# More unread TensorE products at the rests of a fused patch-embedding, attention and expert kernel

## What was changed

`spin` itself stays as it is. In the list, 66 such products stand at 23 places instead of 29 at 9. Most of the new places lie in the work on the first pairs, six in that on pairs 8 to 13, and two at the beginning of the expert stage. A call that names a tile writes that tile's bank and first waits until the tile's reader is done.

```diff
--- before.py
+++ after.py
@@ -1010,17 +1010,18 @@
                                              ws[old % WEIGHTS][:, F + c * D:F + (c + 1) * D], start=(c == 0), stop=(c == FC - 1))
                     last.then_inc(b_dn, 1)
 
-            spin(5); tokens(0); tokens(1); turn_biases(); spin(5); embed(0); tokens(2); spin(5); embed(1); tokens(3)
-            turn_x(0); tokens(4); key_query(0); embed(2); embed(3); take_high(0); spin(3); embed(4); tokens(5)
-            turn_x(1); value(0); key_query(1); turn_x(2); value(1); embed(5); take_high(1); tokens(6); key_query(2)
-            maxima(0, 0); spin(2); turn_x(3); maxima(0, 1); take_high(2); value(2); maxima(0, 2); spin(3)
-            maxima(0, 3); key_query(3); maxima(0, 4); turn_x(4); embed(6); take_high(3); maxima(0, 5); value(3)
-            tokens(7); maxima(1, 0); key_query(4); maxima(1, 1); turn_x(5); turn_max(0); maxima(1, 2); take_high(4)
-            maxima(1, 3); key_query(5); maxima(1, 4); take_high(5); maxima(1, 5); spin(2); score(0, 0); maxima(2, 0)
-            turn_max(1); score(0, 1); maxima(2, 1); embed(7); turn_x(6); maxima(2, 2); score(0, 2); tokens(8)
-            score(0, 3); maxima(2, 3); value(4); score(0, 4); maxima(2, 4); score(0, 5); weigh(0, 0); maxima(2, 5)
-            key_query(6); maxima(3, 0); tokens(9); take_high(6); maxima(3, 1); weigh(0, 1); score(1, 0); maxima(3, 2)
-            embed(8); score(1, 1); maxima(3, 3); score(1, 2); maxima(3, 4); turn_max(2); score(1, 3); turn_context(0)
+            spin(6); tokens(0); tokens(1); turn_biases(); spin(6); embed(0); tokens(2); spin(6); embed(1); tokens(3)
+            spin(2); turn_x(0); tokens(4); key_query(0); spin(2); embed(2); embed(3); take_high(0); spin(3); embed(4)
+            tokens(5); turn_x(1); value(0); key_query(1); turn_x(2); value(1); embed(5); take_high(1); tokens(6)
+            key_query(2); maxima(0, 0); spin(3); turn_x(3); maxima(0, 1); take_high(2); value(2); maxima(0, 2)
+            spin(3); maxima(0, 3); key_query(3); maxima(0, 4); turn_x(4); embed(6); take_high(3); maxima(0, 5)
+            value(3); tokens(7); maxima(1, 0); key_query(4); maxima(1, 1); turn_x(5); turn_max(0); maxima(1, 2)
+            take_high(4); spin(1); maxima(1, 3); key_query(5); maxima(1, 4); spin(1); take_high(5); maxima(1, 5)
+            spin(6); score(0, 0); maxima(2, 0); turn_max(1); score(0, 1); maxima(2, 1); embed(7); turn_x(6)
+            maxima(2, 2); score(0, 2); tokens(8); score(0, 3); maxima(2, 3); value(4); score(0, 4); maxima(2, 4)
+            spin(1); score(0, 5); weigh(0, 0); maxima(2, 5); key_query(6); maxima(3, 0); tokens(9); take_high(6)
+            maxima(3, 1); weigh(0, 1); score(1, 0); maxima(3, 2); embed(8); score(1, 1); maxima(3, 3)
+            spin(1, 'av1', 0); score(1, 2); spin(1, 'av1', 0); maxima(3, 4); turn_max(2); score(1, 3); turn_context(0)
             weigh(1, 0); maxima(3, 5); score(1, 4); embed(9); turn_c(0); maxima(4, 0); score(1, 5); turn_max(3)
             maxima(4, 1); score(2, 0); weigh(1, 1); score(2, 1); maxima(4, 2); value(5); score(2, 2); maxima(4, 3)
             project(0); score(2, 3); turn_context(1); score(2, 4); weigh(2, 0); score(2, 5); maxima(4, 4); turn_x(7)
@@ -1044,32 +1045,33 @@
             weigh(7, 1); score(8, 2); turn_max(9); turn_context(7); score(8, 3); weigh(8, 0); maxima(10, 1)
             score(8, 4); turn_c(7); count(4); maxima(10, 2); score(8, 5); turn_x(12); embed(13); maxima(10, 3)
             score(9, 0); weigh(8, 1); maxima(10, 4); key_query(12); turn_context(8); project(7); take_high(12)
-            turn_c(8); turn_x2(5); maxima(10, 5); score(9, 1); spin(2, 'av1', 8); maxima(11, 0); score(9, 2)
-            turn_max(10); route(5); maxima(11, 1); score(9, 3); project(8); score(9, 4); tokens(14); score(9, 5)
-            maxima(11, 2); weigh(9, 0); score(10, 0); maxima(11, 3); count(5); score(10, 1); maxima(11, 4); value(11)
-            score(10, 2); weigh(9, 1); maxima(11, 5); turn_x2(6); embed(14); score(10, 3); value(12); turn_context(9)
-            turn_x(13); score(10, 4); route(6); maxima(12, 0); turn_c(9); turn_max(11); key_query(13); maxima(12, 1)
-            project(9); maxima(12, 2); count(6); take_high(13); turn_x2(7); tokens(15); score(10, 5); maxima(12, 3)
-            weigh(10, 0); score(11, 0); maxima(12, 4); turn_x(14); weigh(10, 1); score(11, 1); turn_context(10)
-            score(11, 2); embed(15); route(7); score(11, 3); turn_c(10); maxima(12, 5); key_query(14); maxima(13, 0)
-            project(10); take_high(14); turn_x2(8); maxima(13, 1); weigh(11, 0); score(11, 4); count(7); turn_max(12)
-            maxima(13, 2); route(8); score(11, 5); maxima(13, 3); weigh(11, 1); maxima(13, 4); score(12, 0); value(13)
-            maxima(13, 5); turn_x(15); score(12, 1); turn_x2(9); turn_context(11); key_query(15); maxima(14, 0)
-            turn_c(11); count(8); take_high(15); maxima(14, 1); project(11); turn_max(13); maxima(14, 2); score(12, 2)
-            route(9); maxima(14, 3); score(12, 3); weigh(12, 0); score(12, 4); value(14); maxima(14, 4); value(15)
-            score(12, 5); maxima(14, 5); turn_x2(10); score(13, 0); weigh(12, 1); score(13, 1); maxima(15, 0)
+            spin(2, 'xtr', 12); turn_c(8); turn_x2(5); maxima(10, 5); score(9, 1); spin(2, 'av1', 8); maxima(11, 0)
+            score(9, 2); turn_max(10); route(5); maxima(11, 1); score(9, 3); project(8); score(9, 4); tokens(14)
+            score(9, 5); maxima(11, 2); weigh(9, 0); score(10, 0); spin(2, 'o', 8); maxima(11, 3); count(5)
+            score(10, 1); maxima(11, 4); value(11); score(10, 2); weigh(9, 1); maxima(11, 5); turn_x2(6); embed(14)
+            score(10, 3); value(12); turn_context(9); turn_x(13); score(10, 4); route(6); maxima(12, 0); turn_c(9)
+            turn_max(11); key_query(13); maxima(12, 1); project(9); maxima(12, 2); count(6); take_high(13); turn_x2(7)
+            tokens(15); score(10, 5); maxima(12, 3); weigh(10, 0); score(11, 0); maxima(12, 4); turn_x(14)
+            weigh(10, 1); score(11, 1); turn_context(10); score(11, 2); embed(15); route(7); score(11, 3); turn_c(10)
+            maxima(12, 5); key_query(14); maxima(13, 0); project(10); take_high(14); turn_x2(8); spin(3, 'av1', 10)
+            maxima(13, 1); weigh(11, 0); score(11, 4); count(7); turn_max(12); maxima(13, 2); route(8); score(11, 5)
+            maxima(13, 3); weigh(11, 1); maxima(13, 4); spin(2, 'rank', 7); score(12, 0); value(13); maxima(13, 5)
+            turn_x(15); score(12, 1); turn_x2(9); turn_context(11); key_query(15); maxima(14, 0); turn_c(11); count(8)
+            take_high(15); maxima(14, 1); project(11); turn_max(13); maxima(14, 2); score(12, 2); route(9)
+            maxima(14, 3); score(12, 3); weigh(12, 0); score(12, 4); value(14); maxima(14, 4); value(15); score(12, 5)
+            spin(4, 'av0', 12); maxima(14, 5); turn_x2(10); score(13, 0); weigh(12, 1); score(13, 1); maxima(15, 0)
             count(9); turn_max(14); score(13, 2); turn_context(12); route(10); score(13, 3); maxima(15, 1)
             weigh(13, 0); score(13, 4); maxima(15, 2); turn_x2(11); count(10); score(13, 5); maxima(15, 3); route(11)
             score(14, 0); weigh(13, 1); score(14, 1); maxima(15, 4); count(11); score(14, 2); maxima(15, 5)
             turn_c(12); score(14, 3); turn_max(15); turn_context(13); score(14, 4); weigh(14, 0); score(14, 5)
             project(12); turn_c(13); score(15, 0); weigh(14, 1); score(15, 1); project(13); score(15, 2)
             turn_context(14); score(15, 3); weigh(15, 0); score(15, 4); turn_c(14); score(15, 5); spin(2, 'cntr', 13)
-            weigh(15, 1); turn_context(15); project(14); step_b(0, -1, -2); turn_c(15); step_b(-1, 0, -1); turn_x2(12)
-            project(15); step_b(1, -1, 0); step_b(2, 1, -1); route(12); step_b(3, 2, 1); step_b(4, 3, 2)
-            step_b(5, 4, 3); turn_x2(13); step_b(6, 5, 4); step_b(7, 6, 5); count(12); turn_x2(14); step_b(8, 7, 6)
-            route(13); step_b(9, 8, 7); route(14); step_b(10, 9, 8); turn_x2(15); count(13); step_b(11, 10, 9)
-            step_b(12, 11, 10); route(15); step_b(13, 12, 11); count(14); step_b(14, 13, 12); step_b(15, 14, 13)
-            count(15)
+            weigh(15, 1); spin(1, 'cntr', 13); turn_context(15); project(14); step_b(0, -1, -2); spin(6, 'cntr', 14)
+            turn_c(15); step_b(-1, 0, -1); turn_x2(12); project(15); step_b(1, -1, 0); step_b(2, 1, -1); route(12)
+            step_b(3, 2, 1); step_b(4, 3, 2); step_b(5, 4, 3); turn_x2(13); step_b(6, 5, 4); step_b(7, 6, 5)
+            count(12); turn_x2(14); step_b(8, 7, 6); route(13); step_b(9, 8, 7); route(14); step_b(10, 9, 8)
+            turn_x2(15); count(13); step_b(11, 10, 9); step_b(12, 11, 10); route(15); step_b(13, 12, 11); count(14)
+            step_b(14, 13, 12); step_b(15, 14, 13); count(15)
 
             for t in range(15, GRID + 1):
                 step_b(t + 1, t, t - 1)
```

## The program it belongs to

```python
# patches of 16 x 16, noisy linear layers, gate, projection, position code
g = _noisy_linear(x, W1_w, W1_b, W1_sw, W1_sb, eps_in1, eps_out1)
h = g * jnp.tanh(jax.nn.softplus(g)) * _noisy_linear(x, W2_w, ...)
h = _pos_encoding(h @ W3_w.T + W3_b)
h = jnp.concatenate([h, txt], axis=1)                 # (32, 192, 128)
# attention on the normalized rows: 8 heads of 16, softmax, projection, layer norm
h = h + _L0_attn_ref(_layernorm(h), W_q, W_k, W_v, W_o, ln_gamma, ln_beta)
# 8 experts of width 512, each token weighs its two best ones
logits = xf @ router_w
gate_vals, idx = jax.lax.top_k(logits, 2)
for e in range(E):
    y = _layernorm(xf + relu(xf @ w1[e] + b1[e]) @ w2[e] + b2[e], gamma[e], beta[e])
    out = out + sum_over_k(where(idx == e, softmax(gate_vals), 0))[:, None] * y
h = h + out
```

## Where the time went without the edit

| | |
|---|---|
| time, median of 3 runs | 516.33 us (515.53 to 516.73) |
| profiled execution, its own time | 514.19 us |
| span of its profile | 512.5 us |
| mean granted TensorE clock, share of full speed | 0.98 |
| TensorE matmul busy | 463.9 us, 91% |
| TensorE weight load busy | 360.2 us, 70% |
| VectorE busy | 419.0 us, 82% |
| ScalarE busy | 362.1 us, 71% |
| GpSimd busy | 306.3 us, 60% |

### One profiled run, no edit

How to read it: one execution, slowest core, us unless ns; L and a number is a source line. 1 busy time by engine, 2 the same in 40 slices (tenths; PEclk the granted TensorE clock), 3 DMA queues, 4 the chain that set the end, 5 groups by cost and what they waited for, 6 DMA issues and landing times.

```text
span 512.5 us, 15204 instructions
## 1 busy us (share of the span) xinstructions
PE 463.9 (91%) x4498; PEld 360.2 (70%) x4498; DVE 419.0 (82%) x1711; ACT 362.1 (71%) x834; POOL 306.3 (60%) x447
## 2 busy tenths in 40 slices
PE   3789788999999998979896999999999999999784
PEld 3665355667656666646564899999989999999641
DVE  5898777889988989988786987798999888888675
ACT  5477557879777958677764878677667787777472
POOL 2363110346687788887777976777777775545510
PEclk9999798999989999999899999999999999999989
DMA  5469832065452532426215746759878888884598
GB/s 155 117 195 286 264 105 60 4 184 164 125 175 66 171 99 75 126 89 182 65 57 184 248 142 189 215 152 279 250 222 263 234 268 238 246 233 151 187 334 256
DMA packets 73395, 90.39 MB, mean 176 GB/s; under 512 B 9070, under 2 KB 57105, under 8 KB 73314
## 3 DMA queue, kind: packets, MB, share of 16 engines
q1 hardware_dynamic: 52466, 66.43, 44.8%
q0 software_dynamic: 6416, 12.93, 7.2%
q10 hardware_dynamic: 14432, 10.06, 6.3%
HBM read 63.25 MB, written 30.79 MB: 184 GB/s over the span
## 4 chain that ended last, share of the span: by engine, by line
PE 49%; POOL 12%; issue 11%; DVE 11%; ACT 4%; DMA 3%; SPq 1%; ACTq 1%; POOLq 0%; DVEq 0%
PE sbk L997 13%; POOL sorted_d L1725 7%; PE avb L1009 7%; PE mbk L1009 6%; PE avb L912 3%; PE mbk L870 3%; PE sbk L897 3%; PE sbk L837 3%; DMA stk<-expert_d 3%; PE avb L915 2%; DVE mx L1216 2%; PE mbk L987 2%; PE gen L941 1%; PE mbk L924 1%; PE gen L818 1%
## 5 line engine op out<-in xcount | busy, mean ns | idle before, releaser
L1725 POOL DMA_INDIRECT sorted_d<-pay,slot x96 | 95.2, 992 | 34.2 <-issue 25.8
L1216 DVE TENSOR_REDUCE mx<-mbk 128x4 f32<-128x768 f32 x96 | 91.4, 952 | 22.4 <-PE mbk L870 21.7
L657 ACT ACTIVATE pexs<-sbk 128x768 f32<-128x768 f32 x96 | 77.7, 810 | 26.9 <-PE sbk L897 26.1
L1739 POOL DMA_INDIRECT expert_d<-pexs,dest x70 | 69.9, 998 | 38.2 <-issue 18.4
L997 PE MATMUL sbk<-pexs 128*128 128x256 f32 (+1 forms) x224 | 50.5, 368 | 0.0
L705 ACT ACTIVATE pexs<-sbk,xins 128x256 f32<-128x256 f32 (+1 forms) x112 | 44.4, 460 | 8.6 <-issue 4.4
L997 PE MATMUL sbk<-pexs,stk 128*128 128x256 f32 (+1 forms) x224 | 48.1, 358 | 0.3 <-ACT pexs L705 0.2
L705 ACT ACTIVATE pexs<-sbk,w12s 128x256 f32<-128x256 f32 (+1 forms) x112 | 42.6, 450 | 8.0 <-PE sbk L997 6.5
L1739 POOL DMA_INDIRECT expert_d<-xT,dest x33 | 32.8, 994 | 19.4 <-DVE xT L1519 10.8
L870 PE MATMUL mbk<-stk 48*64 48x192 f16 (+1 forms) x512 | 33.9, 255 | 8.8 <-DVE mx L1216 8.2
L997 PEld LDWEIGHTS sbk<-pexs 128*128 128x128 f32 x224 | 39.0, 191 | 3.8
(11 more groups left out here) (278 smaller groups left out, 1212.7 us busy)
## 6 DMA issues: line engine op xcount, KB each, us to landing
stk<-pack_d SPq DMA_DIRECT2D x28, 512.0 KB
pexs<-pack_d SPq DMA_DIRECT2D x28, 512.0 KB, 4.7
stack_d<-kqs ACTq DMA_DIRECT2D x48, 192.0 KB
stk<-stack_d SPq DMA_DIRECT2D x64, 144.0 KB, 2.9
xn<-sorted_d SPq DMA_DIRECT2D x47, 132.0 KB
pack_d<-in_w SPq DMA_DIRECT2D x16, 256.0 KB
xins<-in_xp SPq DMA_DIRECT2D x16, 128.0 KB, 4.0
hs<-in_txt SPq DMA_DIRECT2D x16, 128.0 KB, 3.8
```

The source lines that it names most:

```text
L657: act.activation(pex[p % 2][m][:, :, :], sbk[:, :, 0:COLS], ACT.Exp, scale=0.25).then_inc(a_pex, 1)
L1216: dve.tensor_reduce(dst, mbk[:, :, 0:COLS].rearrange("p h (c s) -> p h c s", c=2), AX.X, ALU.max).then_inc(d_mx, 1)
L1725: pool.indirect_dma_start(sorted_d[:, :], bass.IndirectOffsetOnAxis(ap=slot[p % 6][:, 2 * k + w:2 * k + w + 1], axis=0), pay[p % 6][:, k, ...
L1739: pool.indirect_dma_start(expert_d[:, :], bass.IndirectOffsetOnAxis(ap=dest[fin % DESTS][:, k:k + 1], axis=0), ye[fin % RESULTS][:, k, :], ...
```

## Forecast, written ahead of the run

TensorE was taken as busy for 91% of the span, with 49% of the last chain. Gains of 1.7 and 0.5 us less 0.5 us of overruns gave 1.7 us, from 516.3 to 514.6 us, range 511.4 to 517.6 us.

## Timing with the edit

Run time stayed within half a per cent, down by 0.35%.

| | before | after |
|---|---|---|
| median, first comparison | 515.61 us (20 runs) | 513.84 us (20 runs) |
| ratio, 95% interval | | 0.9965 (0.9948 to 0.9982) |
| profiled execution, its own time | 514.19 us | 517.41 us |
| span of its profile | 512.5 us | 515.7 us |
| TensorE matmul busy | 463.9 us, 91% | 472.9 us, 92% |

The changed kernel is faster by 0.35% (0.18 to 0.52%), 1.8 us of median. The forecast was 514.6 us. Runs over 1.5% above the fastest of their kernel, four of all that follow, count as slow and are left out of every ratio, mean and slope. The two profiled executions stand the other way round: that of before lies 1.4 us under its median, that of after is the slowest of its 20 runs. So the two traces show where the clock falls and what waits, but their difference in length isn't that of the kernels.

A forecast was written before the change was run, and what follows sets the result against it.

The forecast's parts named there:

- A product costs at most 0.36 us and most fit into rests: Across the list: two products took 0.71 us; all 37 would be 13 us on the chain, most stand at rests.
- the overruns, booked at 0.5 us: Across the list: products that overrun their rests of 0.3 to 1.3 us lose 0.5 us together.
- The rest ahead of the first score costs nothing and filling it is the largest term, 1.7 us: First score: four more products add 1.4 us to a 1.95 us rest; two thirds of the dip behind it gained.
- What a microsecond of lower clock costs: At 59 to 65 us, where the chain is all TensorE, the first dip costs some 2.5 us.
- How much lower clock goes away: Two thirds of the first dip, 1.7 us gained, and 0.5 us from dips at 79 to 82 and 140 to 150 us.
- Between 164 and 278 us a filled rest gives little because the chain goes through GpSimd: Between 164 and 278 us: chain mostly through GpSimd, so a dip filled there gives little; no size given.
- Falls that move and products that delay at half clock, the way to a slower kernel: Along the chain: rests of 1 us remain, dips move, new products delay half-clock steps; 517.8 us; slower has chance 0.20.

The follow-up runs named there:

- two later comparisons: Unedited changed kernel rerun beside the kernel before, once on each of two chips: ratios 0.9930 and 0.9932, mean times 513.7 and 513.4 us.
- third profile of the changed kernel: Profile of the unedited changed kernel run on the second chip beside the kernel before: ratio 0.9932, mean time 513.4 us.

## Afterwards

### Why the prediction was right, and which steps of it were not

The prediction said faster, 514.6 us, 1.7 us less; the kernel took 513.84 us, 1.8 us less, in the first comparison and 3.4 to 3.8 us less by the means of two later comparisons. The main cause is that TensorE spends less time at its lower clock of 1.2 GHz: 12.8 us a run instead of 27.0 us, over 23 runs of the changed kernel and 63 of the one before, worked out from the mean granted clock of each run. (The changed kernel's 20 runs of the first comparison had 16.8 us; the clock of before isn't on record there.) A run gives back 0.24 us for each microsecond of that, by 164 runs; 14.2 x 0.24 is 3.4 us, as much as the smaller of the measured differences. With every product taken out the lower clock was 32.4 us and the time 517.8 us, against 517.1 us for the kernel before; that rise of time is within its noise. A longer wait for data could lengthen a run and let the clock fall as well, so the slope alone isn't proof. But where the wait is left out the clock itself shows a price: from the first score to the first `weigh`, the same steps of the changed kernel took 9.80 us with 6.8 us at the lower clock and 8.67 us with 3.4 us. And four products added at one rest took 9.5 us of lower clock and 2.9 us of time away.

**A product costs at most 0.36 us and most fit into rests: right.** Six took 1.60 us, 0.27 us each, and a rest of 1.59 us was left behind them. Of the overruns, booked at 0.5 us, the traces show this much: with six products instead of five ahead of the first `tokens` step, that step starts at 12.78 us instead of 12.44 us, and the next steps run 0.5 us late up to 29 us. Part of that is chance: the next `tokens` step starts at 18.43 to 18.45 us in four traces with six products there, and at 17.42 to 18.03 us in three that have five and begin as the kernel before.

**The rest ahead of the first score costs nothing and filling it is the largest term, 1.7 us: right in sign, and the gain in size as a mean; the fall behind it is only part of it.** Two products stood at this rest near 57 us, and six stand there now. With only these four products added to the kernel before, the time fell by 0.55% (0.21 to 0.90%), 2.9 us of mean. The picture behind the term was right only in part. I expected that two thirds of the fall of the clock at 58 us, 4.5 of 6.8 us, would go. With six products at the rest it lasted 3.4 us in three traces and 6.8 to 6.9 us in three, 5.1 us in the mean, and with two it lasted 6.8 and 10.2 us. That is some 3.4 us less, while the four products took 9.5 us of lower clock from a run; where the others went isn't shown. In the first profile of the changed kernel the fall lasted as long as before, and because the rest was filled and the fall came later, it lay wholly in work: the eight products of `tokens` took 2.08 us instead of 1.86 us. The rest itself isn't fixed either. With the same two products ahead of it, it was 1.95 us in one execution and 3.07 us in another, in programs that are the same up to there.

**What a microsecond of lower clock costs: right for the first fall, too high for a whole run.** I took 2.5 us for the first fall, whose length was 6.8 us (0.81 and 0.51 in two windows of 5 us), so 0.37 us for each. Between two traces of the changed kernel it is 0.33 us there (1.1 us for 3.4 us), and between two programs that are the same up to there 0.44 us (0.9 us for 2.0 us). Over whole runs it is 0.24 us. Other falls may lie where TensorE waits or where another engine sets the time, which would make them cheaper; that wasn't split up. The Trainium skill, in "TensorE: Matmul & The Clock Gate", section "Terms", gives a penalty of half the throttled time at half rate; by that figure 14.2 us would be an estimated 7.1 us. The means show about half of it, 3.4 to 3.8 us, and they decide.

**How much lower clock goes away: too low.** Two thirds of the first fall and a share of two others were some 6 us; it was 14.2 us. The two errors of size work against each other, 2.2 us of gain forecast and 3.4 us found. That the forecast of 1.7 us met the 1.8 us of the first comparison so closely is in part luck; the later comparisons have twice as much. I had read the falls of one trace as the kernel's own. They are one draw: in traces of the changed kernel the falls between 75 and 300 us stand at 84 and 271 us in one, and at 81, 163, 231 and 272 us in another.

**Between 164 and 278 us a filled rest gives little because the chain goes through GpSimd: open.** With only the 20 products from pair 8 on, the ratio was 0.9978 (0.9948 to 1.0008). With only the 17 on the first pairs it was 0.9943 (0.9910 to 0.9976), which puts most of the gain where the forecast had it, though the two intervals overlap. The chain itself didn't stay where it was. From 262 to 272 us it goes through GpSimd in the kernel before (shares of the stretch, by engine and line):

```profile
by line: POOL sorted_d L1725 70.4%; issue 29.7%; POOLq L1723 1.3%; POOLq L1722 0.3%; POOLq L96 0.2%
```

and through TensorE, ScalarE and a rest of 2.23 us in the changed one:

```profile
by line: issue 27.1%; PE sbk L897 16.9%; ACT pexs L657 16.4%; PE avb L912 12.5%; PE gen L941 8.6%; PE mbk L924 6.5%; PE avb L915 6.5%; PE gen L877 4.9%; PE gen L931 3.3%; ACTq L96 0.2%
```

It does so in all three traces of the changed kernel and in that with only the 17 products on the first pairs, and in none of the other five.

**Falls that move and products that delay at half clock, the way to a slower kernel: partly there, too small.** A fall at about 271 us stands in four of the five traces that have all or all but one of the new products on the first pairs, the four whose chain goes through TensorE there. It stands behind a new rest of 1.6 to 2.3 us ahead of the first score of pair 15; the fifth trace has the rest, 1.55 us, without the fall. In the trace of the changed kernel ScalarE issued the store of that pair's maxima and SyncE the load behind it 3.27 us later:

```profile
265.98 0.27 ACTq L652 DMA_DIRECT2D max_d<-mxT  x1
```

```profile
269.25 0.46 SPq L457 DMA_DIRECT2D stk<-max_d  x1
```

In the kernel before the same two stand 1.46 us apart:

```profile
263.01 0.27 ACTq L652 DMA_DIRECT2D max_d<-mxT  x1
```

```profile
264.47 0.45 SPq L457 DMA_DIRECT2D stk<-max_d  x1
```

The gap was 2.5 to 3.3 us in all five of those traces and 1.2 to 1.5 us in the other four, one of which has only the four new products ahead of the first score. What lengthens it wasn't tried. In the four traces in which the clock falls there, the chain goes through TensorE at that place, so the fall should give back part of the gain; how much wasn't measured.

The Trainium skill, in "TensorE: Matmul & The Clock Gate", section "HAM oscillation — how this bites in real kernels", tells of kernels in which waits for transfers let the clock fall again and again; the falls behind the rests at 57 us in the kernel before and at 269 us in the changed one agree, both of them rests in which TensorE waits for a load. The traces add that a rest of 2.38 us at 279 us in the kernel before was followed by no fall (1.00 from 280 to 290 us), so a rest alone doesn't say whether one comes.

### What to carry to other kernels

Where an engine's clock falls at rests, read the clock from many runs and not from one trace: a mean granted clock for each run, set against its time, gives a price of lower clock in this kernel, and that price times the change of the mean is an estimate of the gain. Check the price on a stretch of equal steps behind a rest, since a longer wait can lengthen a run and let the clock fall at once. Fill first the rest that ends with outside data and lies on TensorE's part of the chain; four products there gave 2.9 us where all 37 gave 3.8 us beside them. Before a delay in one or two profiles is put down to a change, undo that one thing and run it: here a delay of over 2 us stood in two profiles of the changed kernel and not in its third, and taking the suspected product out made nothing faster.

### What the hardware showed beside that

In two traces of the changed kernel a shift of 0.5 us at the start grew to more than 2 us before the first `maxima` step (39.82 and 40.10 us against 37.37 us). Part of it is VectorE beside GpSimd. VectorE's timeline in the changed kernel:

```profile
31.83 0.91 DVE L1162 TENSOR_SCALAR gg<-gn 128x128 f32<-128x128 f32 x1
32.77 0.95 DVE L1167 RECIPROCAL gr<-gg 128x128 f32<-128x128 f32 x1
33.76 0.95 DVE L1172 SCALAR_TENSOR_TENSOR gt<-gn,gr 128x128 f32<-128x128 f32 x1
```

GpSimd's at the same time:

```profile
31.58 2.98 POOL L1690 TENSOR_TENSOR kept<-hs,lnb 128x384 f32<-128x384 f32 x3
```

and the kernel before:

```profile
30.72 0.23 DVE L1160 TENSOR_SCALAR gg<-gn 128x128 f32<-128x128 f32 x1
30.98 0.95 DVE L1165 RECIPROCAL gr<-gg 128x128 f32<-128x128 f32 x1
31.97 0.29 DVE L1170 SCALAR_TENSOR_TENSOR gt<-gn,gr 128x128 f32<-128x128 f32 x1
31.07 3.01 POOL L1688 TENSOR_TENSOR kept<-hs,lnb 128x384 f32<-128x384 f32 x3
```

The first operation is done 0.12 us before GpSimd's three additions begin in the kernel before, and falls into them in the changed one: it takes 0.91 us instead of 0.23 us, and the third 0.95 us instead of 0.29 us. But in the kernel before the third ran at full speed beside the additions, so which operations meet is a matter of a few tenths of a microsecond. The Trainium skill, in "SBUF — State Buffer", section "SBUF: two separate sides", describes a port pair that VectorE and GpSimd take exclusively, for a whole instruction; the operations of 0.9 us agree with it, and the third operation's 0.29 us in the kernel before shows no such wait. What decides is not the product at the start alone: the third profile of the changed kernel starts its first `tokens` step as late as the first profile (12.79 against 12.78 us), but its first operation here ran at 31.26 us, 0.12 us clear of the additions, and took 0.23 us. So some 0.6 us in a single execution decide over 1.3 us in these two operations.
